# Two column tiles of the array for the value products of a ViT tower, and one copy for z

## The chip, the cores and the metric

The kernel runs on one NeuronCore of a Trainium2 chip, a core with five engines that run their own instruction streams and meet at semaphores: TensorE (PE, and PEld for its weight loads), VectorE (DVE), ScalarE (ACT), GpSimd (POOL) and SyncE (SP, which here only issues DMAs). The metric is the device time of one execution in microseconds (us).

## What is computed

64 images of 3 x 96 x 96 are cut into 36 patches of 16 x 16, and each patch becomes a token of 192 channels. Two blocks with a residual follow. With `h` of shape (64, 36, 192), 12 heads of 16 channels:

```python
h = patches @ W.T + b
# block 1: causal attention with squared scores
q, k, v = heads(LN(h) @ Wqkv.T + b)
q, k = rope(rmsnorm(q)), rope(rmsnorm(k))
pattern = square(q @ k.T / 16) * causal
h = h + merge(pattern @ v) @ Wo.T
# block 2: softmax attention whose projections get a routed low-rank term
x = LN(h)
probs = softmax(x @ Wg.T + bg)
combine = top2(probs)
qkv = x @ Wqkv.T + b + 2 * (((x @ A.T + ba) * combine) @ B + combine @ bb)
h = h + merge(softmax(q @ k.T / 4) @ v) @ Wproj.T + bproj
```

The change touches the two products with the values, `pattern @ v` and `softmax(...) @ v`, and the way their results (called z) reach the two output projections.

## The kernel before

The 2304 tokens are 18 tiles of 128 tokens for everything that works on rows of tokens, and 22 groups of whole images for the attention: 20 groups of three images and two of two. Every engine has its list of steps written out by hand (`tokens(0); tokens(1); turn_xn(0); ...`), and a step waits for semaphores of other engines. TensorE's list interleaves the stages of several tiles and groups, so that while one tile waits for ScalarE or VectorE another one's matmuls run. The change leaves all five lists as they are.

The 12 heads are two chunks (`c`) of two halves (`f`) of three heads. `HH` is 3, `C` is 96 (the channels of a chunk), `S` is 36 (tokens of an image), `KEYS` is 108 (three heads' keys of one image, one under the other in the partitions).

The steps around the change:

- `values1(g)` (lines 474 to 489) and `values2(g)` (lines 637 to 651) multiply, for each image `i` and chunk `c` of the group, a stationary operand of 108 rows and 96 columns (the spread values `v1x` or `v2x`, both halves side by side, three heads in each) by a moving operand of 108 rows and 72 columns (the pattern or the probabilities of both halves). In the result of 96 partitions and 72 columns only two blocks are wanted: partitions 0 to 47 for half 0 and partitions 48 to 95 for half 1; the others are products of one half's values with the other half's pattern. An fp32 matmul of the source becomes two pairs of a weight load and a matmul, so a group of three images is 6 matmuls in the source and 12 pairs in the trace.
- `copy_z1(g)` (lines 804 to 819) and `copy_z2(g)` (lines 895 to 910) on ScalarE bring z from PSUM to the rings `z1T` and `z2T` with two copies: the first takes all 96 partitions from the columns of half 1, the second, which waits for the first by a semaphore of its own (`z1_below_set`, `z2_below_set`), overwrites partitions 0 to 47 from the columns of half 0.
- `output1(t)` (lines 491 to 503) and `output2(t)` (lines 653 to 667) multiply a tile of z by the output weights `o1_w` and `o2_w`, 96 rows for each chunk. In `z2T` partition 96 is a row of ones (`ones_row`, line 1028) that meets the bias in partition 96 of `o2_w`.
- z1 lies in PSUM bank 0, which `tokens(t)` for even t and `output1` use too; z2 lies in bank 4, which `project_k1` uses too. Each of these waits for `z1_copied` or `z2_copied`.
- `load_o1` and `load_last` (lines 329 and 340) are the DMAs of the output weights in SyncE's list. `pads_set` is set by VectorE's last memset at the start (lines 1232 to 1240).

Of the kernel before, what the change touches and what calls it, by code (L numbers as in the profile page):

```python
# [8 lines left out]
def vit_tower(nc, x_tiles, w_tok, b_tok, w_qkv1, w_qkv1_rest, w_o1, g_rows, rope_rows, causal_keep, head_rows,  # L9
# [13 lines left out]
    DH = 16  # L23
# [11 lines left out]
    E = 8  # L35
    R = w_lora.shape[0]
# [40 lines left out]
    with ExitStack() as ctx:  # L77
# [16 lines left out]
        o1_w = sb("o1_w", [C, CH, D])  # L94
# [5 lines left out]
        o2_w = sb("o2_w", [C + 1, CH, D])  # L100
# [154 lines left out]
        z1_below_set = sem("z1_below_set")  # L255
        z2_below_set = sem("z2_below_set")
# [22 lines left out]
        def _(sp):  # L279
# [49 lines left out]
            def load_o1():  # L329
                sp.dma_start(o1_w[:, :, :], w_o1).then_inc(o1_in, 16)  # L330
# [9 lines left out]
            def load_last():  # L340
                sp.dma_start(o2_w[0:C, :, :], w_o2).then_inc(last_in, 16)
                sp.dma_start(o2_w[C:C + 1, 0, :], b_proj).then_inc(last_in, 16)
# [30 lines left out]
        def _(pe):  # L373
# [12 lines left out]
            def tokens(t):  # L386
# [5 lines left out]
                else:  # L392
# [3 lines left out]
                    issued["tokb"] = t + 1  # L396
                pe.wait_ge(x_in[t % NX], loads(t, NX))
# [76 lines left out]
            def values1(g):  # L474
# [8 lines left out]
                dst = ps_z1[0:C, 0:CP * n * S].rearrange("p (c f t) -> p c f t", c=CH, f=2)  # L483
                for i in range(n):
                    v = v1x[g % NV][:, i, :].rearrange("k (e c) -> k c e", c=CH)
                    for c in range(CH):
                        mm = nc.tensor.matmul(dst[:, c, :, i * S:(i + 1) * S], v[:, c, :],  # L487
                                              pat[g % NB][:, 2 * c * n + i:2 * c * n + n + i + 1:n, :], start=True, stop=True)
                mm.then_inc(z1_done, 1)

            def output1(t):
# [4 lines left out]
                if t == 0:  # L496
                    pe.wait_ge(o1_in, 16)
                pe.wait_ge(z1_copied, group_of(P * t + P - 1) + 1)
                at = P * t % ZRING
                for c in range(CH):  # L500
                    mm = nc.tensor.matmul(ps_y1, z1T[0:C, c, at:at + P], o1_w[:, c, :],  # L501
# [135 lines left out]
            def values2(g):  # L637
# [7 lines left out]

                for i in range(n):
                    v = v2x[g % NV][:, i, :].rearrange("k (e c) -> k c e", c=CH)
                    for c in range(CH):
                        mm = nc.tensor.matmul(ps_z2[0:C, (c * n + i) * 2 * S:(c * n + i + 1) * 2 * S], v[:, c, :],  # L649
                                              prob[g % NB][:, (c * n + i) * 2:(c * n + i + 1) * 2, :], start=True, stop=True)  # L650
                mm.then_inc(z2_done, 1)

            def output2(t):
# [4 lines left out]
                if t == 0:  # L658
                    pe.wait_ge(last_in, 16 * 2)
# [3 lines left out]
                for c in range(CH):  # L663
                    rows = slice(0, C + 1 - c)
# [58 lines left out]
        def _(act):  # L723
            copy = nc.scalar.copy

            below = collections.Counter()
# [77 lines left out]
            def copy_z1(g):  # L804
# [7 lines left out]
                z = ps_z1[0:C, 0:CP * n].rearrange("p (c f t) -> p c f t", c=CH, f=2)  # L812
                for at, off, count in pieces(first, n, ZRING):

                    below["z1"] += 1
# [668 lines left out]
```

## Time and profile before

| | |
|---|---|
| time, median of 3 runs | 290.06 us (289.89 to 290.13) |
| the profiled execution's own time | 291.11 us |
| its span, first to last instruction | 289.3 us |
| mean granted TensorE clock | 0.988 of 2.4 GHz |
| busy: PE, PEld, DVE, ACT, POOL | 271.6, 260.7, 223.2, 202.0, 131.9 us |

Busy time of PE comes from matmuls that overlap one another and whose ends are modelled, so the pace of TensorE is read here from the starts of instructions that follow one another: a row of the timeline gives the start of a run of n equal instructions, how long the run took and, in the row of its line, how long one takes; (run less one) divided by (n less 1) is the distance from start to start. It is called the pace of a pair below, a pair being one weight load and one matmul.

### The profile page before, as it was taken

Reading aid. Unit: us, or ns where it says so; the run is one execution under the profiler, and the core shown is the slowest. Engines: PE = TensorE matmul, PEld = TensorE weight load, DVE = VectorE, ACT = ScalarE, POOL = GpSimd, SP = SyncE. Lnnn points to the kernel's source line nnn. Section 1 sums busy time; section 2 is a strip of 40 time slices with the busy share of each in tenths; the row PEclk is TensorE's granted clock in tenths of the full one; section 3 lists DMA queues with packets and bytes.
Section 4 is the critical chain, followed back from the end, with each engine's and each line's share of the span. In section 5 each row is a group of like instructions: output and inputs, shape, how many; then the busy total and the mean of one; then the engine's idle time right before and its main releaser. Section 6 shows DMA issues by size and latency. Waiting matters only on the chain.

```text
span 289.3 us, 7497 instructions
## 1 busy us (share of the span) xinstructions
PE 271.6 (94%) x2250; PEld 260.7 (90%) x2250; DVE 223.2 (77%) x776; ACT 202.0 (70%) x585; POOL 131.9 (46%) x91
## 2 busy tenths in 40 slices
PE   4879999899999999999999999999999999998785
PEld 3769998799999899989999999999999999988674
DVE  2278999998977976798889688798787977776650
ACT  0435788686777868586767886877866897976741
POOL 6047999455558421565608452726205501221140
PEclk9999999999999999999999999999999999999995
DMA  6872423330211320021425001221120211012210
GB/s 169 315 244 72 128 54 79 91 126 21 50 43 30 86 56 14 8 77 35 100 50 162 2 14 38 67 65 32 41 46 28 55 35 35 15 30 39 74 36 27
DMA packets 43760, 19.43 MB, mean 67 GB/s; under 512 B 32590, under 2 KB 40847, under 8 KB 43722
## 3 DMA queue, kind: packets, MB, share of 16 engines
q1 hardware_dynamic: 42594, 18.22, 24.0%
q10 hardware_dynamic: 1128, 0.74, 1.0%
q8 instruction: 20, 0.33, 0.5%
q14 instruction: 18, 0.15, 0.2%
HBM read 13.63 MB, written 5.31 MB: 65 GB/s over the span
## 4 chain that ended last, share of the span: by engine, by line
PE 64%; DVE 16%; ACT 7%; issue 5%; POOL 4%; DMA 2%; SPq 1%; POOLq 0%; ACTq 0%; DVEq 0%
PE psum L376 9%; PE psum L603 7%; PE psum L401 6%; PE psum L649 6%; PE psum L470 6%; PE psum L487 5%; PE psum L665 4%; POOL rms L1363 3%; PE psum L501 3%; DMA x_sb<-in_x_tiles 2%; PE psum L572 2%; PE psum L574 1%; PE psum L576 1%; PE psum L575 1%; DVE den L1218 1%
## 5 line engine op out<-in xcount | busy, mean ns | idle before, releaser
L1363 POOL TENSOR_TENSOR rms<-ms,minus_half 128x24 f32<-128x24 f32 x18 | 76.4, 4246 | 22.7 <-DVE ms L1040 22.7
L1369 POOL TENSOR_TENSOR en<-en,rden 72x648 f32<-72x648 f32 (+1 forms) x22 | 29.1, 1322 | 61.4 <-DVE rden L1223 61.4
L401 PE MATMUL psum<-tok_w,x_sb 128*128 128x192 f32 x216 | 42.1, 349 | 5.2 <-DMA x_sb<-in_x_tiles 5.2
L401 PEld LDWEIGHTS psum<-tok_w,x_sb 128*128 128x128 f32 x216 | 37.8, 204 | 6.3 <-DMA x_sb<-in_x_tiles 6.0
L603 PE MATMUL psum<-k2T,q 96*72 96x108 f32 x256 | 29.2, 257 | 0.8 <-issue 0.5
L649 PE MATMUL psum<-prob,v2x 108*96 108x72 f32 x256 | 26.7, 255 | 1.1 <-ACT prob L893 1.1
L470 PE MATMUL psum<-q,k 96*108 96x72 f32 x256 | 27.6, 257 | 0.0
L649 PEld LDWEIGHTS psum<-prob,v2x 108*96 108x96 f32 x256 | 25.8, 171 | 1.7 <-issue 1.7
L603 PEld LDWEIGHTS psum<-k2T,q 96*72 96x72 f32 x256 | 25.0, 143 | 1.9 <-issue 1.0
L470 PEld LDWEIGHTS psum<-q,k 96*108 96x108 f32 x256 | 26.3, 175 | 0.3 <-issue 0.2
L487 PE MATMUL psum<-pat,v1x 108*96 108x72 f32 x256 | 26.1, 251 | 0.0
L487 PEld LDWEIGHTS psum<-pat,v1x 108*96 108x96 f32 x256 | 25.0, 168 | 0.3
L1358 POOL TENSOR_TENSOR rstd<-var,minus_half 128x1 f32<-128x1 f32 x18 | 9.9, 549 | 32.0 <-DVE var L1125 32.0
L1342 POOL TENSOR_TENSOR rstd<-var,minus_half 128x1 f32<-128x1 f32 x18 | 10.8, 599 | 29.2 <-DVE var L996 29.1
L880 ACT ACTIVATE k2T<-psum,hmask 96x256 f32<-96x256 f32 (+1 forms) x60 | 22.2, 448 | 2.2 <-PE psum L376 2.2
L1218 DVE TENSOR_REDUCE den<-en 72x18 f32<-72x648 f32 (+1 forms) x22 | 17.5, 795 | 5.1 <-ACT en L887 5.0
L1092 DVE TENSOR_TENSOR k<-k1T,hmask 96x324 f32<-96x324 f32 (+2 forms) x48 | 20.4, 468 | 0.9 <-ACT k1T L796 0.9
L1203 DVE TENSOR_REDUCE nm<-psum 72x18 f32<-72x648 f32 (+1 forms) x22 | 17.7, 803 | 3.7 <-PE psum L603 3.3
L864 ACT ACTIVATE q<-psum,hmask 96x256 f32<-96x256 f32 (+1 forms) x40 | 15.9, 462 | 4.0 <-PE psum L376 4.0
L887 ACT ACTIVATE en<-en 72x648 f32<-72x648 f32 (+1 forms) x22 | 16.0, 727 | 3.6 <-DVE en L1211 3.5
L665 PE MATMUL psum<-o_w,z2T 97*128 97x192 f32 (+1 forms) x72 | 16.3, 351 | 1.7 <-ACT z2T L909 1.7
L1211 DVE TENSOR_TENSOR en<-psum,nm 72x648 f32<-72x648 f32 (+1 forms) x22 | 17.6, 798 | 0.4
(140 smaller groups left out, 756.0 us busy)
## 6 DMA issues: line engine op xcount, KB each, us to landing
x_sb<-in_x_tiles SPq DMA_DIRECT2D x17, 384.0 KB, 3.6
v_rows<-v SPq DMA_DIRECT2D x36, 96.0 KB, 1.7
v1x<-v_rows SPq DMA_DIRECT2D x120, 13.5 KB
v2x<-v_rows SPq DMA_DIRECT2D x120, 13.5 KB
out_h<-out_all SPq DMA_DIRECT2D x18, 96.0 KB, 1.7
z2T<-in_w_qkv SPq DMA_DIRECT2D x2, 356.0 KB
tok_w<-in_w_tok SPq DMA_DIRECT2D x3, 192.0 KB, 3.6
w_in<-in_w_qkv SPq DMA_DIRECT2D x2, 288.0 KB, 8.2
```

What stands on the lines that cost most here:

```text
L376: return nc.tensor.transpose(dst, src, ident[0:n, 0:n])
L401: mm = nc.tensor.matmul(ps_tok[t % 2], x_sb[t % NX][:, c, :], tok_w[:, c, :], start=(c == 0), stop=(c == CK - 1))
L470: mm = nc.tensor.matmul(dst[:, c, :, i * S:(i + 1) * S], k1[g % NB][:, c, i, :], q1[:, c, :, at:at + S], start=True, stop=True)
L487: mm = nc.tensor.matmul(dst[:, c, :, i * S:(i + 1) * S], v[:, c, :], pat[g % NB][:, 2 * c * n + i:2 * c * n + n + i + 1:n, :], start=True, ...
L603: mm = nc.tensor.matmul(ps_s2[:, c, i * HH:(i + 1) * HH, :], q2[:, c, at:at + S, :].rearrange("r q f -> r (q f)"), k2T[:, c, :, at:at + S] ...
L649: mm = nc.tensor.matmul(ps_z2[0:C, (c * n + i) * 2 * S:(c * n + i + 1) * 2 * S], v[:, c, :], prob[g % NB][:, (c * n + i) * 2:(c * n + i + ...
L665: mm = nc.tensor.matmul(ps_y2, z2T[rows, c, at:at + P], o2_w[rows, c, :], start=(c == 0), stop=(c == CH - 1))
L880: op = nc.scalar.activation(k2T[:, :, h, at:at + count], k[:, :, off:off + count], ACT.Copy, scale=hmask[:, h:h + 1])
L1092: op = nc.vector.tensor_tensor(k1[g % NB][:, c, i:i + num, :].rearrange("p i (h j) -> p i h j", j=S), k1T[:, c, at:at + count].rearrange(" ...
L1218: nc.vector.tensor_reduce(den[g % NB][:, :, 0:n], en[g % NB][:, :, 0:n, :], AX.X, ALU.add).then_inc(den_set, 1)
L1363: nc.gpsimd.tensor_tensor(rms[t % NB][:, :], ms[t % NB][:, :], minus_half[:, :], ALU.pow)\
L1369: nc.gpsimd.tensor_tensor(en[g % NB][:, :, 0:n, :], en[g % NB][:, :, 0:n, :], rden[g % NB][:, :, 0:n].unsqueeze(3).broadcast_to([2 * S, CH ...
```

## The change

The two halves of a chunk become two matmuls, each with 48 stationary columns and 36 moving columns, placed in the column tiles of the array that begin at columns 0 and 64. Half 0 of z lands in PSUM partitions 0 to 47, half 1 in partitions 64 to 111; nothing that is not wanted is computed. One ScalarE copy of 112 partitions takes both. The output weights are spread in the same way over 112 partitions, with zeros in partitions 48 to 63, and the row of ones moves from partition 96 to 112. For the zeros and for the unused partitions of the two PSUM banks VectorE gets four memsets more at the start, for which `tokens(0)`, `load_o1` and `load_last` now wait.

```diff
+    HR = HH * DH
+    ZR = 64 + HR
...
-        o1_w = sb("o1_w", [C, CH, D])
+        o1_w = sb("o1_w", [ZR, CH, D])
...
-        o2_w = sb("o2_w", [C + 1, CH, D])
+        o2_w = sb("o2_w", [ZR + 1, CH, D])
...
             def load_o1():
-                sp.dma_start(o1_w[:, :, :], w_o1).then_inc(o1_in, 16)
+
+                sp.wait_ge(pads_set, PADS)
+                sp.dma_start(o1_w[0:HR, :, :], w_o1[0:HR]).then_inc(o1_in, 16)
+                sp.dma_start(o1_w[64:ZR, :, :], w_o1[HR:C]).then_inc(o1_in, 16)
...
             def load_last():
-                sp.dma_start(o2_w[0:C, :, :], w_o2).then_inc(last_in, 16)
-                sp.dma_start(o2_w[C:C + 1, 0, :], b_proj).then_inc(last_in, 16)
+                sp.wait_ge(pads_set, PADS)
+                sp.dma_start(o2_w[0:HR, :, :], w_o2[0:HR]).then_inc(last_in, 16)
+                sp.dma_start(o2_w[64:ZR, :, :], w_o2[HR:C]).then_inc(last_in, 16)
+                sp.dma_start(o2_w[ZR:ZR + 1, 0, :], b_proj).then_inc(last_in, 16)
...
+                if t == 0:
+                    pe.wait_ge(pads_set, PADS)
                 pe.wait_ge(x_in[t % NX], loads(t, NX))
...
-                dst = ps_z1[0:C, 0:CP * n * S].rearrange("p (c f t) -> p c f t", c=CH, f=2)
-                for i in range(n):
+                for i, c, f in itertools.product(range(n), range(CH), range(2)):
                     v = v1x[g % NV][:, i, :].rearrange("k (e c) -> k c e", c=CH)
-                    for c in range(CH):
-                        mm = nc.tensor.matmul(dst[:, c, :, i * S:(i + 1) * S], v[:, c, :],
-                                              pat[g % NB][:, 2 * c * n + i:2 * c * n + n + i + 1:n, :], start=True, stop=True)
+                    mm = nc.tensor.matmul(ps_z1[64 * f:64 * f + HR, (c * n + i) * S:(c * n + i + 1) * S],
+                                          v[:, c, f * HR:(f + 1) * HR], pat[g % NB][:, (2 * c + f) * n + i, :],
+                                          start=True, stop=True, tile_position=(0, 64 * f))
                 mm.then_inc(z1_done, 1)
...
-                    mm = nc.tensor.matmul(ps_y1, z1T[0:C, c, at:at + P], o1_w[:, c, :],
+                    mm = nc.tensor.matmul(ps_y1, z1T[0:ZR, c, at:at + P], o1_w[:, c, :],
...
-
-                for i in range(n):
+                rows = by_rows(prob[g % NB], g).rearrange("k b t -> k (b t)")
+                for i, c, f in itertools.product(range(n), range(CH), range(2)):
                     v = v2x[g % NV][:, i, :].rearrange("k (e c) -> k c e", c=CH)
-                    for c in range(CH):
-                        mm = nc.tensor.matmul(ps_z2[0:C, (c * n + i) * 2 * S:(c * n + i + 1) * 2 * S], v[:, c, :],
-                                              prob[g % NB][:, (c * n + i) * 2:(c * n + i + 1) * 2, :], start=True, stop=True)
+                    mm = nc.tensor.matmul(ps_z2[64 * f:64 * f + HR, (c * n + i) * S:(c * n + i + 1) * S],
+                                          v[:, c, f * HR:(f + 1) * HR], rows[:, (c * n + i) * 2 * S + f:(c * n + i + 1) * 2 * S:2],
+                                          start=True, stop=True, tile_position=(0, 64 * f))
                 mm.then_inc(z2_done, 1)
...
-                    rows = slice(0, C + 1 - c)
+                    rows = slice(0, ZR + 1 - c)
...
-                z = ps_z1[0:C, 0:CP * n].rearrange("p (c f t) -> p c f t", c=CH, f=2)
+                z = ps_z1[0:ZR, 0:CH * n].rearrange("p (c t) -> p c t", c=CH)
                 for at, off, count in pieces(first, n, ZRING):
-
-                    below["z1"] += 1
-                    copy(z1T[0:C, :, at:at + count], z[:, :, 1, off:off + count]).then_inc(z1_below_set, 1)
-                    act.wait_ge(z1_below_set, below["z1"])
-                    op = copy(z1T[0:HH * DH, :, at:at + count], z[0:HH * DH, :, 0, off:off + count])
+                    op = copy(z1T[0:ZR, :, at:at + count], z[:, :, off:off + count])
                 op.then_inc(z1_copied, 1)
...
                 if g == 0:
-                    act.wait_ge(w2_set, 2)
+                    act.wait_ge(ones_set, 1)
...
-                nc.vector.memset(z2T[C:C + 1, 0, :], 1.0).then_inc(ones_set, 1)
+                nc.vector.memset(z2T[96:P, 0, :], 1.0).then_inc(ones_set, 1)
...
+            for w in (o1_w, o2_w):
+                nc.vector.memset(w[32:64, :, :], 0.0)
+            for bank in (ps_z1, ps_z2):
+                nc.vector.memset(bank[32:64, 0:CH * 3 * S], 0.0)
```

`copy_z2` is changed as `copy_z1` is.

## Rows read from the trace of the kernel before

**Rows 1.** The page, parts 1 and 2: busy time of TensorE and its clock.
```profile
PE 271.6 (94%) x2250; PEld 260.7 (90%) x2250; DVE 223.2 (77%) x776; ACT 202.0 (70%) x585; POOL 131.9 (46%) x91
...
PE   4879999899999999999999999999999999998785
```

**Rows 2.** Busy time in two stretches: us, busy (x instructions) by engine, clock.
```profile
24.00:240.00 216.00, 213.39 (x1826) 207.47 (x1824) 183.62 (x644) 164.47 (x484) 111.83 (x65) 1.00 0.23 55
240.00:289.30 49.30, 41.49 (x347) 37.89 (x347) 28.72 (x91) 30.36 (x88) 9.24 (x9) 0.93 0.16 37
```

**Rows 3.** Timeline of PE, 208 to 211 us: start, duration, instructions in a row.
```profile
208.16 1.28 PE L603 MATMUL psum<-k2T,q 96*72 96x108 f32 x12
209.28 1.21 PE L649 MATMUL psum<-prob,v2x 108*96 108x72 f32 x12
210.29 0.44 PE L530 MATMUL psum<-w_high,x2h 128*128 128x424 f32 x1
```

**Rows 4.** Groups by line, one row for each form: busy us, mean ns.
```profile
L376 PE MATMUL psum<-ident,qk 128*96 128x128 f32 x72 | 10.8, 272 | 0.0
...
L487 PE MATMUL psum<-pat,v1x 108*96 108x72 f32 x256 | 26.1, 251 | 0.0
L649 PE MATMUL psum<-prob,v2x 108*96 108x72 f32 x256 | 26.7, 255 | 1.1 <-ACT prob L893 1.1
L649 PEld LDWEIGHTS psum<-prob,v2x 108*96 108x96 f32 x256 | 25.8, 171 | 1.7 <-issue 1.7
...
L376 PE MATMUL psum<-ident,en 72*108 72x72 f32 x128 | 11.7, 226 | 1.1 <-issue 0.8 <-POOL en L1369 0.3
```

**Rows 5.** Timeline of PE and PEld, 276 to 279 us, at the full clock.
```profile
276.37 0.54 PE L376 MATMUL psum<-ident,en 72*108 72x72 f32 x6
...
277.58 1.14 PEld L649 LDWEIGHTS psum<-prob,v2x 108*96 108x96 f32 x12 [0.50 <-issue]
277.61 1.26 PE L649 MATMUL psum<-prob,v2x 108*96 108x72 f32 x12 [0.33 <-ACT prob L893]
```

**Rows 6.** Weight loads of L649 at the half clock: timeline, the line's rows, clock.
```profile
282.96 1.24 PEld L649 LDWEIGHTS psum<-prob,v2x 108*96 108x96 f32 x7
...
L649 PEld LDWEIGHTS psum<-prob,v2x x7: 277/277/284, 283.0 to 283.9; 108*96 108x96 f32 x7
...
283.40:289.30 5.90, 2.63 (x11) 1.95 (x10) 0.53 (x2) 0.55 (x2) 0.00 (x0) 0.50 0.10 33
```

**Rows 7.** Groups of ScalarE: the two copies of z, whole groups only.
```profile
L816 ACT COPY z1T<-psum 96x216 f32<-96x216 f32 x18 | 6.0, 336 | 1.5 <-PE psum L487 1.4
L818 ACT COPY z1T<-psum 48x216 f32<-48x216 f32 x18 | 6.0, 332 | 0.6
```

**Rows 8.** Timeline of ScalarE near the end of the tail, 279 us.
```profile
279.13 0.32 ACT L907 COPY z2T<-psum 96x216 f32<-96x216 f32 x1
279.48 0.33 ACT L909 COPY z2T<-psum 48x216 f32<-48x216 f32 x1
279.72 0.39 ACT L893 COPY prob<-psum 108x288 f32<-108x288 f32 x1
```

**Rows 9.** Timeline, the last steps of the span, all engines.
```profile
284.45 0.27 ACT L907 COPY z2T<-psum 96x144 f32<-96x144 f32 x1 [2.10 <-PE psum L649]
284.75 0.27 ACT L909 COPY z2T<-psum 48x144 f32<-48x144 f32 x1
...
285.17 1.62 PE L665 MATMUL psum<-o_w,z2T 97*128 97x192 f32 x4 [0.76 <-ACT z2T L909]
286.83 0.36 DVE L1230 TENSOR_TENSOR out_all<-psum,h 128x192 f32<-128x192 f32 x1 [3.26 <-PE psum L665]
```

**Rows 10.** Waits of PE for ScalarE's copies of z: us, times, longest.
```profile
PE psum L665 <- ACT z2T L909: 1.7, 2, 1.0
...
PE psum L501 <- ACT z1T L818: 0.2, 1, 0.2
```

**Rows 11.** Timeline of the start: last memsets, first matmul, first work of ScalarE.
```profile
2.67 0.17 DVE L1237 MEMSET cb<- 128x128 f32 x1
...
2.80 0.07 DVE L1239 MEMSET top<- 128x8 f32 x1
...
4.01 4.42 PE L401 MATMUL psum<-tok_w,x_sb 128*128 128x192 f32 x12 [4.01 <-DMA x_sb<-in_x_tiles]
...
9.58 3.71 PE L401 MATMUL psum<-tok_w,x_sb 128*128 128x192 f32 x12 [1.15 <-DMA x_sb<-in_x_tiles]
```

**Rows 12.** Memset of 768 columns, and one DMA issue of SyncE.
```profile
55.33 0.70 DVE L1031 MEMSET z2T<- 1x768 f32 x1 [0.22 <-issue]
...
45.01 0.36 SPq L283 DMA_DIRECT2D x_sb<-in_x_tiles  x1
```

More of the change, by code:

```diff
@@ L253, in vit_tower @@
         out_stored = [sem(f"out_stored{i}") for i in range(NB)]
-        z1_below_set = sem("z1_below_set")
-        z2_below_set = sem("z2_below_set")
         ZEROS = 2 * NV + 1
@@ L496, in output1 @@
                 if t == 0:
-                    pe.wait_ge(o1_in, 16)
+                    pe.wait_ge(o1_in, 16 * 2)
                 pe.wait_ge(z1_copied, group_of(P * t + P - 1) + 1)
@@ L658, in output2 @@
                 if t == 0:
-                    pe.wait_ge(last_in, 16 * 2)
+                    pe.wait_ge(last_in, 16 * 3)
                     pe.wait_ge(ones_set, 1)
@@ L724, in _ @@
             copy = nc.scalar.copy
-            below = collections.Counter()
             def normalize0(t):
@@ L902, in copy_z2 @@
                     act.wait_ge(y2_done, old + 1)
-                z = ps_z2[0:C, 0:CP * n].rearrange("p (c t f) -> p c f t", c=CH, f=2)
+                z = ps_z2[0:ZR, 0:CH * n].rearrange("p (c t) -> p c t", c=CH)
                 for at, off, count in pieces(first, n, ZRING):
-                    below["z2"] += 1
-                    copy(z2T[0:C, :, at:at + count], z[:, :, 1, off:off + count]).then_inc(z2_below_set, 1)
-                    act.wait_ge(z2_below_set, below["z2"])
-                    op = copy(z2T[0:HH * DH, :, at:at + count], z[0:HH * DH, :, 0, off:off + count])
+                    op = copy(z2T[0:ZR, :, at:at + count], z[:, :, off:off + count])
                 op.then_inc(z2_copied, 1)
```

## The prediction

> **What bounds the kernel now.** I read the busy times first, then the same by stretches, then the timeline of TensorE. TensorE is busy for 94% of the span, and in the digits of the slices its row shows 9 from the fourth slice to within four of the end, with one exception [rows 1]. Between 24 and 240 us it is 213.39 us of 216 busy, while VectorE has 183.62 and ScalarE 164.47 [rows 2]. Busy is not peak, so I look at whether the groups of matmuls follow each other without a hole: they do. The twelve matmuls of scores2 start at 208.16, the twelve of values2 at 209.28, the next projection at 210.29 [rows 3]. So for 216 us the kernel takes the time that TensorE needs to get its instructions through, and a change of that time goes into the total almost one to one. Only after 240 us is TensorE idle for some 8 us, and there ScalarE's steps lie on the path.
>
> **How fast a pair goes now.** Twelve weight loads of values2 take 1.14 us, one of them 0.17, so they start every (1.14 - 0.17) / 11 = 0.088 us [rows 4, 5]; with two decimals in the row that is 88 or 89 ns, and I take 89. What sets these 89 ns? A matmul of fp32 goes over its moving columns twice, which at 2.4 GHz is 60 ns for 72 columns, and the transposes of `en`, which also have 72 moving columns, run at (0.54 - 0.226) / 5 = 63 ns [rows 4, 5]. So it is not the moving side. At the half clock the loads of the same line start every (1.24 - 0.28) / 6 = 160 ns [rows 6], which is twice 96 columns at 1.2 GHz. At the full clock twice 96 columns are 80 ns, and the row has 9 more. A pair of the values is bound by its weight load: two passes over the stationary columns and some 9 ns.
>
> **The pace after the change.** A pair then loads 48 columns and moves 36. The load side is 2 x 48 / 2.4 = 40 ns and the same 9, so 49 ns; the moving side is 2 x 36 / 2.4 = 30 ns and below it. The number of pairs doubles. A group of three images has 24 pairs at 49 ns = 1.18 us instead of 12 at 89 ns = 1.07 us, so 0.11 us more, and the 44 groups of both blocks (four of them smaller) give 512 x 2 = 1024 pairs x 49 ns = 50.2 us instead of 512 x 89 ns = 45.6 us: **+4.6 us**. No run of equal pairs in this trace goes below 62 ns, so the 49 are a step beyond what is shown. From above I bound the pair by these 62 to 63 ns [rows 5] (1024 x 62 = 63.5, +17.9 us). From below, if the two tiles load and multiply beside one another, by the moving side with 2 ns, 32 ns (32.8 us, -12.8 us). I take 49, as the same line at two clocks gives it.
>
> **Going into the tiled array and out of it.** All other matmuls of the kernel use the whole array; now 44 times TensorE goes from the whole array to halves and back. The trace has no such change. The rows that come nearest, transposes and projections beside fp32 matmuls, follow each other at the normal pace [rows 3], which says nothing lost, 0. The other end is that the array must be empty: the next weight load would start only when the last matmul has ended, 272 ns after its start for a transpose of 128 columns (which now lets the next matmul begin after 2 x 128 / 2.4 = 107 ns), and its own matmul follows 30 ns behind, as after an idle time (277.58 and 277.61) [rows 4, 5]. That is 302 instead of 109 ns, 0.19 us on the way in, and about as much on the way out, so 0.39 us a group and 17 us in all. I take a value between, nearer to the low end: that weights for another division of the array cannot be loaded beside the running matmul, but need not wait for its modelled end. Then one load is laid open each way, 49 ns for 48 columns and about as much for what the next wide load now hides, 0.1 us a group: **+4.4 us**.
>
> The Trainium skill, page "TensorEngine Tiling (Array Packing)", section "Key Properties", says that changing the tiling mode, not only the tile, drains TensorE, and in the same list that different tiles can load weights and multiply in parallel. The first would put the sum at the upper end of this part and the second at the lower end of the part before; no row of this trace shows either, and each is a rival below with a price from rows.
>
> **ScalarE.** The two copies of a group take 336 and 332 ns for 96 and 48 partitions [rows 7], so the time goes by columns and not by partitions, and one copy of 112 partitions should take 334. Start to start the first copy is 0.35 us ahead of the second, and the second's end comes 0.35 later than the first's [rows 8]. Each of the 44 groups thus gives z some 0.35 us earlier and takes 0.35 us off ScalarE, 15 us in all. Nearly all of it is beside TensorE's work: TensorE's idle time before the output projections that is put down to these copies is 1.7 and 0.2 us in the whole span [rows 10]. What counts is the tail. The last copy pair, 284.45 to 285.02, is followed by the last projection [rows 9]: one copy saves 0.3. Before it at 279.13 the pair holds up `copy_prob` and with it values2(20) [rows 8]: 0.35. The wait for z2 at 272 us is another 0.35. With about 1 us of small holes in the fed part I take **-2 us**, between -0.6 (the last two alone) and -4.
>
> **The rest.** Four memsets more on VectorE: 768 columns take 0.70 us [rows 12] and 8 take 0.07 [rows 11], so 384 take some 0.37 and 216 some 0.23, 1.2 us in all. The old ones end at 2.87, the new ones at about 4.1; the first matmul starts at 4.01 when its DMA lands, and its twelve are then stretched over 4.42 us by DMAs, and the next tile waits for another until 9.58 [rows 11]. A tenth of a microsecond at the start of that is hidden; with faster DMAs it would cost 0.1. `load_o1` and `load_last` are one more issue each on SyncE, 0.36 us [rows 12], with gathers of values queued behind them; no wait of TensorE for gathered values stands in the rows of its line [rows 4], so 0, at worst 0.7. Their own wait for `pads_set` is long met, as is `copy_z2(0)`'s for the row of ones, set at 56 us [rows 12]. The output projections have 112 rows instead of 96, which is no more columns: 0.
>
> **Sum.** +4.6 and +4.4 are work of TensorE; I count 95% of it, since a part falls into the tail beside other waits: +8.6. With -2 the change is +6.6 us. The profiled execution took 291.11 us (289.3 of span and 1.8 around it), 1.05 above the median of the runs, and would take 297.7; against the median this is 290.06 + 6.6 = **296.7 us**. With the way in and out at nothing it is 292.5, at 0.2 us a group 301.
>
> **Rivals.** *The array empties at each change of the division* (0.39 us a group). 290.06 + 0.95 x (4.6 + 17.2) - 2 = 308.8; with a part of it 301 to 309. For it: while it runs now, every load of a group starts beside the matmul before. Against it: other changes of kind cost nothing.
> *A floor for a pair, 62 ns, whatever its size.* 290.06 + 0.95 x 17.9 - 2 = 305. For it: nothing shorter is in the trace. Against: that row is explained by its 72 moving columns twice.
> *The two tiles work beside each other*, so that two pairs in different tiles take little longer than one. At 32 ns the groups take 0.77 instead of 1.07 us. VectorE, 85% busy in the fed stretch [rows 2], would become late next, so I count 75%: 290.06 - 0.75 x 12.8 - 2 = 278.5. At 40 ns it is 290.06 - 0.75 x 4.6 - 2 = 284.6. This is the one on the other side. It decides from the point where two pairs, one in each tile, take less than the 89 ns of the pair they replace. For it: the order of the loop alternates the halves after every two pairs. Against: loads of one tile after another read the same 108 partitions.
> *Pairs near 45 ns and no cost of the way in and out*, with ScalarE's relief worth more than I think (-3): 1024 x 45 = 46.1, +0.5, so 287.6; with 47 ns 289.5. This is the case of no change.
>
> **Chances.** The forecast (292 to 301) 0.35; the array empties (301 to 310) 0.18; the floor of a pair (302 to 310, with part of the former beyond) 0.14; tiles beside each other 0.21; near 45 ns with nothing lost (287 to 291) 0.12. A measurement of this kernel tells about 0.2%, 0.6 us, from no change. Faster by more: 0.21 + 0.04 = 0.25. Within: 0.07. Slower: 0.68. The range goes from 282 (leaves out the fully parallel tiles) to 310.
>
> **What the profile after would show.** The pace of a pair on lines 487 and 649: 49 ns means serial and bound by loads, 62 a floor, 32 to 40 tiles beside each other. The start of the first load of a values group after the matmul before it: 2 ns means that nothing is lost, 200 and more that the array empties. One copy of 112 partitions at 334 ns. The row of TensorE still 9 between 24 and 240 us, with values busier and ScalarE some 15 us less busy. I am wrong if the two halves share time in the array or if the change of division costs nothing or its full price.

## The result, and the profile after

The changed kernel takes **286.06 us** (median of 4 runs, 285.73 to 288.45); the kernel before took 290.00 beside it (median of 4, 289.89 to 290.13). The ratio is 0.9881, 95% interval 0.9836 to 0.9927: 3.4 us faster by the ratio, where 6.6 us slower was forecast. The profiled execution took 285.73 us, with a span of 283.8.

The page after, busy time of each engine, TensorE's row and its clock by slices:

```profile
span 283.8 us, 8479 instructions
PE 259.6 (91%) x2762; PEld 240.8 (85%) x2762; DVE 223.6 (79%) x780; ACT 188.2 (66%) x537; POOL 132.2 (47%) x91
...
PE   3599999799999999999999989999999899898784
...
PEclk9979999999999999999999999999999999999999
```

TensorE, 271.6 us busy before [rows 1], is busy for 259.6, so 12.0 us less, with 512 instructions more. The span shrank by only 5.5 us, so TensorE's idle time grew from 289.3 - 271.6 = 17.7 us to 24.2. ScalarE has 13.8 us less (202.0 to 188.2).

The steps of the values after. First the timeline of TensorE (PE, then PEld: start, duration, instructions in a row, idle time before), then the groups by line and form (busy us, mean ns):

```profile
111.40 0.38 PE L382 MATMUL psum<-ident,xn 128*128 128x128 f32 x2
111.71 0.75 PE L493 MATMUL psum<-pat,v1x 108*48 108x36 f32 x24
...
115.18 0.76 PE L655 MATMUL psum<-prob,v2x 108*48 108x36 f32 x24
115.87 0.40 PE L579 MATMUL psum<-w_high,x2l 121*128 121x288 f32 x1
```

```profile
111.71 0.64 PEld L493 LDWEIGHTS psum<-pat,v1x 108*48 108x48 f32 x24 [0.17 <-issue]
```

```profile
L655 PE MATMUL psum<-prob,v2x 108*48 108x36 f32 x512 | 16.2, 216 | 0.8 <-ACT prob L894 0.7
L655 PEld LDWEIGHTS psum<-prob,v2x 108*48 108x48 f32 x512 | 13.8, 125 | 4.5 <-issue 3.5 <-DVE own L1047 0.3
L819 ACT COPY z1T<-psum 112x216 f32<-112x216 f32 x18 | 6.1, 340 | 0.3 <-PE psum L493 0.2
L906 ACT COPY z2T<-psum 112x216 f32<-112x216 f32 x18 | 6.1, 337 | 1.2 <-PE psum L655 1.1
```

Three readings.

- **The pace.** 24 pairs run in 0.75 us and one matmul takes 0.216: (0.75 - 0.216) / 23 = **23 ns** a pair, where I had forecast 49 and where the 12 wide pairs before had 89. In the record of each instruction, the pairs start two by two, 3 to 10 ns apart, with 46.5 ns from one such couple to the next. The record doesn't say which tile a pair uses; that a couple is one pair of each tile is concluded here, and experiment 1 bears it out. Each tile then has a pair every 46.5 ns. That is my formula, 2 x 48 / 2.4 and some 7 ns, but in two tiles at once.
- **The way in.** The second transpose starts at about 111.50 (the run of two ends at 111.78, and one takes 0.28). The first tiled load starts at 111.71, 0.2 us later; before, the load of a values group started 2 ns after the matmul ahead of it (the median of the groups). It no longer starts beside that matmul, but it doesn't wait for its modelled end either, 0.28 us after its start. Over all groups of 24 the median from the last matmul to the first tiled one is 203 ns (109 before).
- **The way out.** The last tiled matmul starts at 115.18 + 0.76 - 0.216 = 115.72, the next one at 115.87; the median is 145 ns (89 before).

So a group of three images, from the matmul before it to the one behind it, takes 203 + 540 + 145 = 888 ns where it took 109 + 955 + 89 = 1153. That is 0.265 us less, and for 44 groups 11.7 us (a little less, since four groups are smaller and in three places two groups follow each other directly); the page has 12.0. The arithmetic of TensorE is in these three numbers: the pace gave 0.415 us a group, and the way in and out took 0.15 of it back.

**Where the rest went.** Busy time in three stretches: first before, then after (PE, PEld, DVE, ACT, POOL):

```profile
24.00:80.00 56.00, 54.67 (x437) 52.59 (x436) 53.24 (x182) 41.74 (x118) 38.39 (x20) 1.00 0.28 74
80.00:160.00 80.00, 79.18 (x685) 77.26 (x683) 65.84 (x235) 59.65 (x175) 39.85 (x23) 1.00 0.24 59
160.00:240.00 80.00, 79.55 (x709) 77.62 (x707) 64.54 (x229) 63.08 (x193) 33.59 (x23) 1.00 0.17 38
```

```profile
24.00:80.00 56.00, 53.21 (x508) 49.91 (x508) 53.20 (x183) 39.76 (x112) 38.28 (x20) 1.00 0.28 73
80.00:160.00 80.00, 78.50 (x861) 73.55 (x860) 66.36 (x239) 56.55 (x163) 41.03 (x25) 1.00 0.25 60
160.00:240.00 80.00, 76.80 (x905) 71.36 (x903) 65.09 (x230) 59.24 (x179) 32.61 (x21) 1.00 0.18 40
```

And the start of the same values step in both, at the ends of these stretches, the timeline of before and that of after:

```profile
38.29 1.20 PE L487 MATMUL psum<-pat,v1x 108*96 108x72 f32 x12
80.66 1.20 PE L487 MATMUL psum<-pat,v1x 108*96 108x72 f32 x12
159.53 1.23 PE L649 MATMUL psum<-prob,v2x 108*96 108x72 f32 x12
241.75 0.91 PE L487 MATMUL psum<-pat,v1x 108*96 108x72 f32 x8
282.96 1.45 PE L649 MATMUL psum<-prob,v2x 108*96 108x72 f32 x8
```

```profile
38.26 0.75 PE L493 MATMUL psum<-pat,v1x 108*48 108x36 f32 x24
80.70 0.75 PE L493 MATMUL psum<-pat,v1x 108*48 108x36 f32 x24
158.07 0.76 PE L655 MATMUL psum<-prob,v2x 108*48 108x36 f32 x24
238.77 0.57 PE L493 MATMUL psum<-pat,v1x 108*48 108x36 f32 x16
279.39 0.57 PE L655 MATMUL psum<-prob,v2x 108*48 108x36 f32 x16
280.43 0.89 PE L672 MATMUL psum<-o_w,z2T 113*128 113x192 f32 x4 [0.47 <-ACT z2T L906]
281.36 0.36 DVE L1227 TENSOR_TENSOR out_all<-psum,h 128x192 f32<-128x192 f32 x1 [1.50 <-PE psum L672]
```

Up to 80.7 us six groups became shorter, 1.6 us of TensorE, and the step starts where it started: nothing arrived. In that stretch VectorE is busy for 53.2 of 56 us, in both kernels, and TensorE's time turned into idle time (1.3 us in the stretch before, 2.8 after). From 80 to 159 us twelve groups give 3.2 us of TensorE, and 1.5 arrive. From there to 242 us sixteen groups give 4.2 us, and 1.5 arrive. In the tail up to the last values step another 0.6 arrive, of TensorE and ScalarE together, as in the stretches before. The remaining 1.9 us of the 5.5 lie behind the last values step (282.96 to the last addition at 286.83 [rows 9] is 3.87 us, 279.39 to 281.36 is 1.97). There the granted clock of the run before had fallen to half [rows 6], while after it stayed at full speed to the end. That part belongs to this pair of executions as much as to the change. It doesn't carry the result: at the same mean granted clock, 0.993 to 0.994, the changed kernel took 285.73 and 285.91 us, and the kernel before 289.37 to 291.72 in 17 executions beside the experiments, median 289.9, so some 4 us are left.

What TensorE waits for, before and after, some of the larger rows behind the start (in total, times, longest):

```profile
PE psum L376 <- DVE cb L1184: 2.1, 3, 0.9
...
PE psum L649 <- ACT prob L893: 1.1, 3, 0.4
```

```profile
PE psum L382 <- DVE cb L1181: 3.2, 4, 1.1
...
PE psum L672 <- DVE en L1208: 1.3, 1, 1.3
PE psum L382 <- issue: 1.2, 4, 0.4
PE psum L382 <- POOL en L1370: 1.0, 1, 1.0
```

Behind the start no wait stands out. The new idle time is spread over steps of VectorE, ScalarE and GpSimd, each 1.3 us at the longest, in 22 rows of this view where there were 12. What stands out is the place: by the record of each instruction TensorE is idle for 6.8 us directly behind groups of the values, where it was 2.5 before. So 4.4 of the 6.5 us of new idle time lie where TensorE has just become faster and comes to a step that can't start yet.

The added memsets of the start are hidden as forecast: the first matmul starts at 4.38 instead of 4.01 and now waits for VectorE's memset, but the second tile still waits for its DMA until 9.60 (9.58 in [rows 11]).

```profile
4.38 3.92 PE L409 MATMUL psum<-tok_w,x_sb 128*128 128x192 f32 x12 [4.38 <-DVE top L1240]
...
9.60 0.59 PE L409 MATMUL psum<-tok_w,x_sb 128*128 128x192 f32 x2 [1.30 <-DMA x_sb<-in_x_tiles]
```

### The profile page after: what moved, and what is told of

Same layout as the page of the kernel before. It is cut to its first block, busy times and chain, and to the rows that moved or that the text cites. A ratio compares the mean times of both kernels' runs of the same rounds, so it can differ in the third digit from the quotient of the medians.

```text
span 283.8 us, 8479 instructions
## 1 busy us (share of the span) xinstructions
PE 259.6 (91%) x2762; PEld 240.8 (85%) x2762; DVE 223.6 (79%) x780; ACT 188.2 (66%) x537; POOL 132.2 (47%) x91
## 4 chain that ended last, share of the span: by engine, by line
PE 48%; DVE 23%; ACT 10%; issue 9%; POOL 4%; DMA 4%; SPq 1%; POOLq 0%; DVEq 0%; ACTq 0%
PE psum L382 9%; PE psum L610 6%; PE psum L409 5%; PE psum L478 4%; DMA x_sb<-in_x_tiles 4%; PE psum L672 3%; POOL rms L1364 3%; DVE k L1089 2%; PE psum L655 2%; PE psum L508 2%; DVE den L1215 2%; PE psum L579 2%; DVE qkr L1075 1%; DVE ms L1037 1%; DVE other L1062 1%
## 5 line engine op out<-in xcount | busy, mean ns | idle before, releaser
L409 PE MATMUL psum<-tok_w,x_sb 128*128 128x192 f32 x216 | 41.5, 347 | 6.9 <-DVE top L1240 4.4
L1200 DVE TENSOR_REDUCE nm<-psum 72x18 f32<-72x648 f32 (+1 forms) x22 | 17.7, 802 | 3.4 <-PE psum L610 3.1
L865 ACT ACTIVATE q<-psum,hmask 96x256 f32<-96x256 f32 (+1 forms) x40 | 15.9, 465 | 4.6 <-PE psum L382 4.6
L655 PEld LDWEIGHTS psum<-prob,v2x 108*48 108x48 f32 x512 | 13.8, 125 | 4.5 <-issue 3.5
L790 ACT ACTIVATE q<-psum,hmask 96x256 f32<-96x256 f32 (+1 forms) x40 | 15.6, 448 | 2.5 <-PE psum L382 2.5
L672 PE MATMUL psum<-o_w,z2T 113*128 113x192 f32 (+1 forms) x72 | 15.3, 334 | 2.0 <-DVE en L1208 1.3
L493 PEld LDWEIGHTS psum<-pat,v1x 108*48 108x48 f32 x512 | 13.8, 125 | 3.9 <-issue 3.7
L655 PE MATMUL psum<-prob,v2x 108*48 108x36 f32 x512 | 16.2, 216 | 0.8 <-ACT prob L894 0.7
```

The costliest lines, as they stand in the source:

```text
L409: mm = nc.tensor.matmul(ps_tok[t % 2], x_sb[t % NX][:, c, :], tok_w[:, c, :], start=(c == 0), stop=(c == CK - 1))
L655: mm = nc.tensor.matmul(ps_z2[64 * f:64 * f + HR, (c * n + i) * S:(c * n + i + 1) * S], v[:, c, f * HR:(f + 1) * HR], rows[:, (c * n + i) ...
L672: mm = nc.tensor.matmul(ps_y2, z2T[rows, c, at:at + P], o2_w[rows, c, :], start=(c == 0), stop=(c == CH - 1))
L1200: nc.vector.tensor_reduce(nm[g % NB][:, :, 0:n], ps_s2[:, :, 0:n, :], AX.X, ALU.max, negate=True).then_inc(nm_set, 1)
```

## Experiments

Ratios are to the kernel before, run beside each. "Worth x us" is a difference of ratios times 290.

**1. The same work without two tiles side by side.** The loop over the tiles is outermost, so a group runs 12 pairs in one tile and then 12 in the other.

```diff
-                for i, c, f in itertools.product(range(n), range(CH), range(2)):
+                for f, i, c in itertools.product(range(2), range(n), range(CH)):
```

(in `values1` and `values2`.)

> The changed kernel, but all matmuls of half 0 of a group come first and then all of half 1, so that neighbours use the same column tile. If the 23 ns a pair of the changed kernel come from two tiles at work beside each other, a pair in one tile alone takes twice 48 columns at 2.4 GHz and about 7 ns, 47 ns, and a group of three images 24 x 47 = 1.13 us instead of 0.55; TensorE then has 44 x 0.57 = 25 us more work than in the changed kernel, and the kernel takes 298 to 308 us. Rival: small pairs are issued every 23 ns whatever tile they go to. Then a group stays at 0.55 us and the kernel at 286 us.

Measured: 291.85 us, ratio 1.0056 [1.0023, 1.0088], so below the 298 to 308 expected and well above the 286 of the rival. The group in the timeline of TensorE, and its weight loads in three short windows (129.85 to 130.28, 130.41 to 130.42, 130.55 to 130.9):

```profile
129.66 0.30 PE L558 MATMUL psum<-w_high,x2h 128*128 128x288 f32 x1
129.89 1.15 PE L655 MATMUL psum<-prob,v2x 108*48 108x36 f32 x24
130.97 0.44 PE L382 MATMUL psum<-ident,xn 128*128 128x128 f32 x2
```

```profile
129.89 0.49 PEld L655 LDWEIGHTS psum<-prob,v2x 108*48 108x48 f32 x9 [0.17 <-issue]
130.29 0.23 PEld L655 LDWEIGHTS psum<-prob,v2x 108*48 108x48 f32 x6
130.47 0.45 PEld L655 LDWEIGHTS psum<-prob,v2x 108*48 108x48 f32 x8
```

(1.15 - 0.216) / 23 = 40.6 ns a pair on the average instead of 23, with the same way in and out. But 40.6 is not the pace of one tile alone. A load takes 0.126 us, so the loads start every (0.49 - 0.126) / 8 = 46 ns at first, every (0.23 - 0.126) / 5 = 21 ns in the middle, and every (0.45 - 0.126) / 7 = 46 ns at the end. In the record of each instruction the medians over the groups are 47 ns for the first eight distances from start to start (68 for the very first), 24 on the average for the next seven and 46 to 47 for the last eight. One tile alone has a pair every 46 to 47 ns, as expected, and in the middle the last pairs of the first tile and the first of the second run beside each other; which pair belongs to which tile is again concluded and not in the record. So even this order isn't wholly one tile after the other, and a kernel in which it is wasn't run.

The order of the two tiles alone is worth 0.39 us a group, 17.2 us of TensorE for 44 full groups (busy time on the page rises by 13.4, from 259.6 to 273.0), and 5.1 us of the time. With the tiles mostly one after the other the kernel is slower than before, as forecast, by 1.6 us. The sign of the result hangs on their working side by side. The second finding is the share: of 17.2 us only 5.1 reach the total. Where they are lost can be read from the starts of the steps shown above for after: 38.55, 81.17, 161.40, 244.23 and 285.28 us here. The lead of after grows by 0.2 us up to 80 us (of 2.3 us of TensorE in that stretch), then by 2.9 (of 4.7), then by 2.1 (of 6.2), and by 0.4 in the tail.

**2. An excursion to the whole array in the middle of each group.** After the eighth pair one more matmul over the whole array (two pairs, into columns of PSUM that nobody reads), in `values1` and `values2`; the same was put into the kernel before, where no division changes.

```diff
+                    if (i, c, f) == (0, CH - 1, 1):
+                        nc.tensor.matmul(ps_z1[0:C, 440:440 + S], v1x[g % NV][:, i, 0:C], pat[g % NB][:, 0, :],
+                                         start=True, stop=True)
```

> The changed kernel with one more matmul over the whole array amid each group of the values (two pairs of 96 columns and 36 moving columns, its result is not used). Theory: each change between the whole array and its column tiles makes TensorE wait until the matmul before has left it, about 200 ns from a start to the next on the way in and 144 on the way out. The extra then costs both once more, 0.34 us a group, beside its own 0.1 to 0.2 us: 0.45 to 0.55 us a group, 20 to 24 us of TensorE's work, and 300 to 310 us for the kernel. Rival: the pauses at the ends of a group come from its semaphores and not from the change of division. Then no pause stands in the middle, the extra costs 0.15 us a group, and the kernel takes 288 to 292 us.

> The kernel before with the same extra matmul amid each group, here among matmuls of the whole array: the price of the extra alone. Both theories: 0.15 us a group (two loads of 96 columns), 6.6 us of TensorE's work and nearly all of it in the time if TensorE is what the kernel waits for: 295 to 297 us. If other engines are as near to the bound as TensorE, less: 291 to 294 us.

Timeline of TensorE, the changed kernel with it, and the kernel before with it:

```profile
130.02 0.39 PE L658 MATMUL psum<-prob,v2x 108*48 108x36 f32 x8
130.33 0.36 PE L662 MATMUL psum<-prob,v2x 108*96 108x36 f32 x2
130.62 0.57 PE L658 MATMUL psum<-prob,v2x 108*48 108x36 f32 x16
```

```profile
129.35 0.50 PE L652 MATMUL psum<-prob,v2x 108*96 108x72 f32 x4
129.68 0.30 PE L655 MATMUL psum<-prob,v2x 108*96 108x36 f32 x2
129.81 0.91 PE L652 MATMUL psum<-prob,v2x 108*96 108x72 f32 x8
```

Measured: 1.0081 [1.0046, 1.0116] after, 1.0117 [1.0044, 1.0189] before, so 292.3 us, where the theory had 300 to 310 and the rival 288 to 292, and 293.4. The total of the changed kernel alone would not decide for the theory; the timeline does, where the pauses stand in the middle of a group, at a place where the code waits for no semaphore. In the changed kernel a group grows from 540 to 954 ns, so by 0.41 us; in the kernel before by 0.17 us, which is the two pairs. The 0.24 us between them is the price of one way out and one way in, taken together in the middle of a group, with matmuls that are ready. At the ends of a group the two changes take 203 and 145 ns, which is 0.15 more than the 109 and 89 of the kernel before. Both are far above the 0.1 that I took and below the 0.39 of the rival. And again the total takes a share: 18 us of TensorE cost 5.8, and 7.4 us in the kernel before cost 3.4 (46%, with a wide interval).

**3. ScalarE alone, TensorE alone.** The kernel before with the first copy of each pair only (it leaves out the copy of half 0, so z lacks the values of half 0), and the changed kernel with its one copy followed by a second one of the lower half, behind a wait, as before.

```diff
-                    copy(z1T[0:C, :, at:at + count], z[:, :, 1, off:off + count]).then_inc(z1_below_set, 1)
-                    act.wait_ge(z1_below_set, below["z1"])
-                    op = copy(z1T[0:HH * DH, :, at:at + count], z[0:HH * DH, :, 0, off:off + count])
+                    op = copy(z1T[0:C, :, at:at + count], z[:, :, 1, off:off + count])
```

> The kernel before without the second copy of z (half 0 of every chunk is left out of the output): ScalarE's part of the change alone, 0.35 us less for each of 44 groups. Theory: most of the gain comes from TensorE's shorter groups, and this alone brings 0.5 to 1.5 us: 288.5 to 289.5 us. Rival: the gain comes from z being ready earlier and ScalarE's shorter list: 286 to 287 us.

> The changed kernel with a second copy of 48 partitions behind the first, which waits for it as in the kernel before: TensorE's part of the change alone. Theory (the gain is TensorE's): 286.5 to 287.5 us, at most 1.5 above the changed kernel. Rival (the gain is ScalarE's): 289 to 290 us, as before the change.

Measured: 0.9952 [0.9920, 0.9984] for ScalarE's part, -1.4 us (0.5 to 2.3); 0.9919 [0.9869, 0.9970] for TensorE's part, -2.3 us (0.9 to 3.8), 287.7 us where 286.5 to 287.5 was expected. Together -3.7, and the whole change is -3.4: the parts add up within these intervals. ScalarE's 14 us of relief are worth a tenth of themselves, the relief of TensorE, 11.7 us, a fifth.

**4. Is VectorE the new bound?** Both kernels with one of the two instructions of `split_k1` left out from the fourth group of images on (the second chunk of k isn't made anew from then on), some 6.5 us of VectorE.

```diff
-                    for c in range(CH):
+                    for c in range(CH if g < NB else 1):
```

> The kernel before with VectorE's work cut: from the fourth group on, the spread keys of chunk 1 are not written (they keep those of an earlier group), some 20 instructions of 0.48 us less, 9 us. Theory: TensorE sets the pace before the change and VectorE is second, so that this brings 0 to 2 us: 288 to 290 us. Rival: VectorE is as much the bound as TensorE before the change already, and this brings 4 us or more: 286 us or less.

> The changed kernel with the same cut of VectorE's work. Theory: TensorE's groups of the values are 0.28 us shorter, 12 us in all, and what is not found in the time is lost because VectorE and the chains through it are late next. With 9 us less for VectorE the changed kernel gains more than the kernel before does: 3 to 5 us, to 281 to 283 us. Rival: the order of the lists and the latencies hold TensorE up, not VectorE's amount of work: 284.5 to 286 us.

Measured: 0.9945 [0.9902, 0.9988] before, -1.6 us; 0.9842 [0.9806, 0.9878] after, -1.1 us against the 0.9881 of the changed kernel. If VectorE had become the bound, its relief would have to be worth clearly more after than before. It is worth the same within the intervals (after, from 2.8 us down to nothing), and about a fifth of itself, where 3 to 5 us were expected after: the theory that VectorE is the new bound falls. Nor is it ScalarE: the second copies of experiment 3 give it its work back and cost the changed kernel (0.9919 - 0.9881) x 290 = 1.1 us, 3.1 at most by the intervals. GpSimd, 47% busy, wasn't relieved.

The traces of these runs say more about the stretch up to 80 us. Busy time between the starts of the two steps shown above (38.3 and 80.7 us there), for the kernel before, the same with the lighter VectorE, the changed kernel, and the same with the lighter VectorE:

```profile
38.29:80.66 42.37, 41.08 (x341) 39.32 (x340) 40.15 (x142) 32.31 (x95) 26.80 (x14) 1.00 0.27 70
37.76:79.78 42.02, 40.78 (x341) 39.23 (x340) 38.20 (x135) 32.30 (x95) 26.35 (x14) 1.00 0.28 71
38.26:80.70 42.44, 39.69 (x412) 36.72 (x411) 40.17 (x141) 30.51 (x89) 26.71 (x14) 1.00 0.27 68
39.39:81.46 42.07, 39.53 (x412) 36.72 (x411) 38.25 (x134) 30.48 (x89) 26.21 (x14) 1.00 0.27 69
```

The change takes 1.4 us off TensorE here and the stretch doesn't get shorter (42.37 and 42.44). The lighter VectorE has 1.9 us less to do and makes it 0.35 and 0.37 us shorter, in both kernels alike. So VectorE's work counts a little where TensorE's doesn't, but it doesn't set the pace of this stretch by itself either.

**5. Is it the order?** Each engine runs its steps in a fixed order that is written into the kernel. I searched new orders of the same steps for both kernels and ran each kernel in both orders; nothing else changes. The lists of all five queues differ; TensorE's begins

```diff
-            tokens(0); tokens(1); turn_xn(0); tokens(2); project_q1(0); project_k1(0); tokens(3); tokens(4)
+            tokens(0); tokens(1); tokens(2); tokens(3); turn_xn(0); tokens(4); project_q1(0); project_k1(0)
```

> The changed kernel with all five lists put in another order, which a search found over a timing model of the kernel (durations and distances from start to start from the trace of the changed kernel, the ways into and out of the tiled array included). Nothing else is changed. Theory: the lists were laid out for groups of the values of 1.15 us, so that most of TensorE's saved 12 us turns into waits in lists that are not laid out for it; in lists that are, it shows. The model gives 16 us less: 268 to 274 us. Rival: the latencies of the chains or VectorE's amount of work hold the kernel where it is, whatever the order: 282 to 286 us.

> The kernel before with its five lists put in another order by the same search with its own durations: how much the search finds where nothing was changed. Theory: the model gives 10 us less, 278 to 283 us, and some 10 to 12 us above the changed kernel with new lists, which is TensorE's whole saving. Rival (order is not it): 288 to 290 us, and the distance of the two kernels stays at 3 to 4 us.

> The kernel before in the order found for the changed kernel, to part the order from the tiles. Theory: the model gives 283 us and some 4 us less than for the old order, 284 to 288 us; the distance to the changed kernel in the same order is then over 12 us, 4 %. Rival: the new order alone is the gain and the tiles add 3 to 4 us to it as before, so that this one is at 272 to 278 us.

> The changed kernel in the order found for the kernel before. Theory: lists laid out for longer groups hide part of the saving again, and the distance to the kernel before in the same order is about 4 us as in the original order: the model gives 272.3 against 276.7, so 274 to 279 us. Rival: the saving shows in full in any good order, 12 us: 267 to 270 us.

| order | kernel before | kernel after | the change is worth |
|---|---|---|---|
| the original | 1 | 0.9881 [0.9836, 0.9927] | 3.4 us |
| found for before | 1.0037 [1.0004, 1.0070] | 0.9961 [0.9923, 0.9998] | 2.2 us |
| found for after | 1.0237 [1.0162, 1.0312] | 0.9854 [0.9789, 0.9919] | 11.1 us |

The orders gave much less than the timing model with which I searched them had promised: all four times, 285.8, 291.1, 296.9 and 288.9 us by their ratios, lie 8 to 12 us above the ranges expected. The best of them, 0.9854, can't be told from the changed kernel as it is, and the other three are slower than the same kernel in its original order, one of them by little (1.0037). What the table does show is that the worth of the change depends on the order: in the order found for the changed kernel the tiles and the copy are worth 11.1 us, as much as TensorE's saving alone, and in the two others a third or less of it. But those 11.1 us come from the kernel before, which is 6.9 us slower in that order, and not from a faster changed kernel. So the table doesn't show that an order could bring the saving that is missing, nor does it exclude a floor near 286 us that no order passes. That TensorE arrives early at steps whose inputs come later fits the idle time behind the groups of the values; that the order is what makes them late is argued and not shown. Which of those waits an order would have to move wasn't tried one by one. (In the third order the granted clock is between 0.966 and 0.98 in both kernels, below most runs of the other rows, so its absolute times hold some of that.) Whether a better order for the changed kernel exists stays open.

**6. The first stretch by itself.** The changed kernel with the loop of experiment 1 in the first six groups of `values1` only, those that start before 80 us.

```diff
-                for i, c, f in itertools.product(range(n), range(CH), range(2)):
+                steps = [(i, c, f) for i, c, f in itertools.product(range(n), range(CH), range(2))]
+                for i, c, f in (sorted(steps, key=lambda s: s[2]) if g < 6 else steps):
```

> The changed kernel, with the loop over the two tiles outermost in the first six groups of values1 alone, those that start before 80 us. Each of them takes 0.39 us more of TensorE (931 + 203 + 145 ns against 540 + 203 + 145, as the run with all 44 groups in that order showed), 2.35 us in all. Theory of stages: until 80 us VectorE sets the pace (53.2 us busy of 56 both before and after), so the 2.35 us vanish there: against the changed kernel the step at 80.70 us starts at most 0.4 us later than the difference at 38.3 us, and the median stays within 0.5 us of 286.1, ratio to the kernel before 0.986 to 0.990. Rival, a share that is even over the span (the 5.1 us of 17.2 that the total took of all 44 groups, 0.3): 0.7 us at 80 us, median 286.8, ratio 0.9905. Rival that TensorE bounds throughout (0.95): 2.2 us at 80 us and 288.3, ratio 0.9957.

Starts of the steps on TensorE, and the busy times up to 80 us:

```profile
38.67 1.15 PE L494 MATMUL psum<-pat,v1x 108*48 108x36 f32 x24
81.32 0.75 PE L494 MATMUL psum<-pat,v1x 108*48 108x36 f32 x24
158.79 0.75 PE L656 MATMUL psum<-prob,v2x 108*48 108x36 f32 x24
```

```profile
24.00:80.00 56.00, 54.83 (x508) 51.99 (x507) 52.75 (x180) 39.65 (x111) 38.81 (x20) 1.00 0.28 73
```

TensorE is 1.6 us busier there than after (54.83 for 53.21), and the step that started at 80.70 starts at 81.32. Of the 0.62 us of difference 0.41 were there at 38.3 us already (38.67 for 38.26), from the start of that execution. So **0.21 us** of 2.35 arrived: the even share (0.7) and the full one (2.2) fall, and the at most 0.4 of the theory of stages holds. By 159 us it is 0.72 - 0.41 = 0.31. (From step to step the changed kernel takes 42.45 us here by the record of each instruction and 42.43 in the run with two copies, so 0.21 is more than the traces differ by themselves.) This shows that TensorE doesn't set the pace of this stretch; that VectorE does, as the theory says, it doesn't show, and the rows of experiment 4 speak against it. The ratio, 0.9890 [0.9841, 0.9939], excludes the 0.9957 of the last rival, but can't separate the first two, and the median, 287.25 us, is above the 286.6 that the theory allowed; here the trace decides and not the time.

## Why the prediction was wrong

The range, 282 to 310, holds the time; the sign is wrong. By its own steps:

- **The pace of a pair, 49 ns, +4.6 us: this step failed**, and it turned the sign. The formula (two passes over the stationary columns and some 9 ns) came from two clocks of one line and nearly holds within a tile: 46 to 47 ns from pair to pair of one tile, beside the other or alone. What was wrong is the sentence behind it, that 24 pairs therefore take 24 such times. I had read "bound by its weight load" as one loader for the whole array. Two column tiles load and multiply beside each other, at 23 ns a pair: 1024 x 23 ns = 23.6 us instead of 45.6, so -22 us where I had +4.6. The bound from below missed too: 32 ns was the time of one moving stream, so it assumed what was in question. The Trainium skill, page "TensorEngine Tiling (Array Packing)", section "Key Properties", says that different tiles can load weights and multiply in parallel; the trace of after agrees, with 23 ns a pair where one tile alone takes 47 in experiment 1.
- **The way in and out, +4.4 us: mis-sized.** I took 0.1 us a group, from a middle for which I had no row, between the 0 and the 0.39 that rows bounded. In the terms of the sum, where a group is 24 times the pace and something for the way, it is 203 - 109 = 94 ns in and 145 - 23 = 122 ns out, 0.22 us a group and 9.5 us, near the 0.24 of experiment 2. (Against the 89 ns of the way out before, it is the 0.15 us and 6.6 us of the section on the result, beside 18.3 us for the pace; both ways of counting end near the same saving.) The sign for it in the profile after was named, and came: the first load starts 200 ns behind the matmul ahead of it. By the same section of the Trainium skill the change of the mode drains TensorE; the trace agrees as far as this load goes. But the rival that put a price on it, 0.39 us a group, was too dear, since the load starts before the modelled end of that matmul.
- **"I count 95% of it": this step failed**, and it would have failed with any pace. The share came from the row of 24 to 240 us, where TensorE was 99% busy. Cut at 80 and 160 us the same view shows VectorE with 53.24 of 56 us in the first stretch, nearly as busy as TensorE, and there nothing of TensorE's gain arrived, and 0.2 of the 2.35 us that experiment 6 added. Later it is a half and a third. Over the whole kernel the total took 5.1 of 17.2, 5.8 of 18, 3.4 of 7.4 and 2.3 of 11.7 us: between a fifth and a half. So 98.8% busy was no sign that the total follows TensorE, and for slower work neither: 7.4 us more in the kernel before cost 3.4. What holds the rest of the time, the chains between the engines or the order of their steps, stays open; that neither VectorE nor ScalarE does so alone is what the runs show.
- **ScalarE, -2 us: the mechanism and nearly the size.** One copy takes 337 to 340 ns (334 forecast), its row lost 13.8 us of busy time (15 forecast), and alone it is worth 1.4 us, 0.5 to 2.3 by its interval.
- **The start and the DMAs, 0: right.** 9.60 for 9.58 at the second tile. A delay of 0.37 us at the first matmul was hidden, though by more than the tenth I had named.
- **The rival "the two tiles work beside each other"** (0.21) is what happened. It had the direction and the place of the switch, two pairs in less than 89 ns; they take 46. With its 75% it would have given for the real 11.7 us of TensorE and -2 of ScalarE 279.3, 7 us too low. It named VectorE as next; experiment 4 shows that it isn't. The evidence that I held against it, that the loads of both tiles read the same 108 partitions, carries nothing: they start 3 to 10 ns apart.

Of the 5.5 us between the two profiled spans 1.9 go with the clock of the last steps; at an equal mean clock some 4 us are left, so the sign doesn't come from the clock.

## What to carry to other kernels

A matmul that fills half the columns of the array or less can share it. Interleave the pairs of the two tiles, since the same pairs in two blocks run mostly one tile after the other (931 ns a group for 540). Collect the tiled matmuls into long runs, because going in and out cost 0.15 to 0.24 us each time here. And before a saving on the busiest engine is put into a total, cut the span into stretches and follow one late step from stretch to stretch: in this kernel a fifth to a half of what was added to TensorE or taken off it reached the total. Whether a new order can bring the rest stays open; two were tried and neither made the changed kernel measurably faster.

## What was not expected of the hardware

- Two column tiles of 48 columns run fp32 pairs at 23 ns, below the 40 ns of two passes over the 48 columns of one load at 2.4 GHz, because both tiles load at once; one tile alone takes 46 to 47.
- The first load behind a change of the division starts 0.2 us after the start of the matmul ahead of it; without a change it was 2 ns at the start of a values group.
- Two kernels with the same steps in the same order stand 3.8% apart (1.0237 and 0.9854) where in another order they stand 0.8% apart.
